# The causal mask's products of a masked attention: from half of the TensorE array each to a quarter each

## The chip, the cores and the metric

The kernel runs on all 8 cores of one Trainium2 chip, without any exchange between them. Each core computes one quarter of the output rows of one of the two sequences and repeats what it needs of the rest. The metric is the device time in microseconds of the slowest core; lower is better.

## The reference

Four transformer blocks with adaptive layer norms, one after the other, on x of shape 2 x 1024 x 128 (batch, tokens, channels). Only the third block's attention is touched by the change:

```python
h = layernorm(x) * (1 + ca) + sa                       # third block
q, k, v = split(h @ w_in.T, 3); 16 heads of 8 dims
scores = q @ k.T / sqrt(8) + slope[head] * (key - query)
scores = where(key > query, -inf, scores)              # causal
ctx = softmax(scores) @ v
x = x + ga * (ctx @ w_out.T)
```

The first block is an RWKV scan and a ternary MLP, the second a retention and a top-1 mixture of 8 experts, the third this attention and a top-2 mixture, the fourth a differential attention without a mask (for the core's own 256 queries only) and a channel mix.

## The kernel before, in words

Everything is one program per core with five instruction streams (TensorE `pe`, VectorE `dve`, ScalarE `act`, GpSimd `pool`, and the DMA queue `sp`) that meet in semaphores. Tokens are held as 8 tiles of 128. The stages of the four blocks follow each other; each waits for the one before.

The causal attention is the object `A2`: 4 units (groups of 4 heads), 1024 queries, cut in two chunks of 512 queries, so 8 sets `(unit, chunk)`. Two heads form a duo: the rows of one head's queries and keys (48 rows of bf16 parts, and a few rows for the position term and the row maximum) lie in partitions 0 to 63, those of the other in partitions 64 to 127. Two products, one for each half of the partitions, therefore stand side by side in the array, 64 rows by 128 columns each, and write two neighbouring PSUM banks, `ps[:, 2 * buffer + half, ...]`. There are three such buffers of two banks (`BUFFERS = 3`).

Two kinds of work use them. `piece(m)` (line 611) multiplies 128 queries by up to 512 keys, queries on the partitions, and VectorE reads the row maxima from it (line 1227, tile `mcol`); 64 of the pieces reach the diagonal. `scores(k)` (line 636) multiplies 128 keys by up to 512 queries, keys on the partitions, and ScalarE takes the exponential from it (line 1049); 64 of the 96 score steps hold a diagonal block. `weighted(b)` (line 652) multiplies the exponentials by the values: four products of 128 rows by 32 output partitions, one for each head, in float32, so each has two records in the trace. `turn_max` (line 621) transposes the maxima, which go over ScalarE (`copy_max`, line 1038) and GpSimd (lines 471 to 477, then DMAs at line 484) back into the rows of `qs`, for which the first `scores` of each set waits. `turn_out` (line 663) turns a finished set's result.

The order in which TensorE takes all of these is fixed ahead by `plan_rows`: in step k `scores(k)`, then the pieces that are due, then `weighted` of an earlier block. TensorE waits for a buffer until VectorE or ScalarE has read what it held three uses earlier (`buffer_free`).

The mask is added on TensorE by `both_masked` (the products at line 595), which is called once for each diagonal piece and once for each diagonal score step, 128 times in all, always behind the two products of its piece or step and in the same two banks. It adds a 128 x 128 bf16 mask (0 or -1e30) to both banks, by an identity as the stationary operand and the mask as the moving one. For each bank only the 64 rows of its own half of the array may be used, so each bank gets two products: `ident16[rows, 0, :]` is those rows of the identity and `ident16[rows, 1, :]` those rows of the identity rolled by 64, and the mask is held the same two ways. Each of the four products streams 128 columns through 64 rows by 128 columns of the array, though its stationary operand is zero in 64 of the columns.

Of the kernel before, what the change touches and what calls it, by code (L numbers as in the profile page):

```python
# [21 lines left out]
P = 128  # L22
# [47 lines left out]
HALF = 64  # L70
# [115 lines left out]
def adaln_stack(nc, x_in, wmod_in, w_in, columns_in, rows_in, expertb_in, ident_in, rope_in, rope_own_in, masks_in,  # L186
# [5 lines left out]
    with ExitStack() as ctx:  # L192
# [19 lines left out]
        ident16, mask16 = half16[:, 0:2, :], half16[:, 2:6, :].rearrange("p (w o) t -> p w o t", w=2)  # L212
# [27 lines left out]
        ps = ctx.enter_context(nc.psum_tensor("ps", [P, 8, CH], F32))  # L240
# [327 lines left out]
        def attention_products(pe, a, amid=()):  # L568
# [20 lines left out]

            def both_masked(buffer, at, which):  # L590

                for other in range(2):
                    for half in range(HALVES):
                        rows = slice(HALF * half, HALF * (half + 1))
                        last = pe.matmul(ps[:, 2 * buffer + half, at:at + P], ident16[rows, other, :], mask16[rows, which, other, :],  # L595
                                         start=False, stop=other == 1)
                return last

            def piece(m):

                i, unit, duo, qt, pc, keys = a.pieces[m]
                if m == 0 or a.last_piece[i - 1] == m - 1:
                    for name, count in loaded(a, i):
                        pe.wait_ge(s(name), count)
                use = ("piece", m)
                buffer_free(use)
                diag = a.causal and (pc + 1) * CH >= P * (qt + 1)
                at = a.duo(unit, duo)
                for half in range(HALVES):
                    rows = slice(HALF * half, HALF * half + a.max_row)  # L610
                    last = pe.matmul(ps[:, 2 * a.buffer[use] + half, 0:keys],  # L611
                                     q_stack(a, qt // a.otiles)[rows, at, qt % a.otiles * P:(qt % a.otiles + 1) * P],
                                     ks[rows, at, pc * CH:pc * CH + keys], start=True, stop=not diag)
                if diag:
                    last = both_masked(a.buffer[use], keys - P, 1)
                last.then_inc(s(n + "_mxmm"), 1)
# [6 lines left out]
            def scores(k):  # L623

                b, duo = divmod(k, DUOS)
                i, unit, qc, kt, f = a.blocks[b]
                if duo == 0 and b in a.starts:
                    pe.wait_ge(s(f"{n}_mld{i % 2}"), 16 * 6 * (i // 2 + 1))
                use = ("score", k)
                buffer_free(use)  # L630
                diag = a.causal and kt >= TPC * qc
                at = a.duo(unit, duo)
                for j in range(a.kpb):
                    for half in range(HALVES):
                        rows = slice(HALF * half, HALF * half + a.max_row + 3)
                        last = pe.matmul(ps[:, 2 * a.buffer[use] + half, j * a.qwidth + f:(j + 1) * a.qwidth],  # L636
                                         ks[rows, at, (kt + j) * P:(kt + j + 1) * P],
                                         q_stack(a, qc)[rows, at, f:a.qwidth], start=True, stop=not diag)
                if diag:
                    last = both_masked(a.buffer[use], f, 0)  # L640
                last.then_inc(s(n + "_sc"), 1)
# [1189 lines left out]
```

## Time and profile before

| | us |
|---|---|
| median of 3 runs | 679.76 (677.31, 679.76, 695.54) |
| profiled execution, whole | 678.29 |
| its span, slowest core (core 4) | 676.5 |
| spans of the 8 cores | 663.1 to 676.5 |
| TensorE, VectorE, ScalarE, GpSimd busy | 480.6, 390.7, 237.1, 108.1 |

The span runs from the first to the last instruction of a core; 1.8 us of the profiled execution lie around it. Matmul records have modelled ends, so that neighbouring ones overlap in the records; their starts are what to compare. The granted clock is the TensorE clock that the chip allowed, 1.0 being 2.4 GHz and 0.5 being 1.2 GHz.

### The profile page before, as it was taken

The page shows a single profiled execution, that of the slowest core. Times are in us where ns is not written, and L with a number is a line of the kernel's source. Part 1 is how long each engine was busy: PE and PEld are TensorE (multiplying, and loading weights), DVE is VectorE, ACT ScalarE, POOL GpSimd, SP SyncE. Part 2 cuts the span into 40 slices and gives each one's busy share as a digit, 9 for nine tenths or more (in the row PEclk, how much of TensorE's full clock was granted, in tenths as well). Part 3 has the DMA queues.
Part 4 walks back from the last instruction along what each step waited for, and adds up shares of the span by engine and source line. Part 5 has one row for each costly group of instructions (what it writes and reads, how often), then busy time and mean ns, then how long its engine had stood idle before and what let it go on. Part 6 is the DMA issues. An engine that isn't in the chain of part 4 may idle for free.

```text
span 676.5 us, 8080 instructions; the slowest of 8 cores (663.1 to 676.5 us)
## 1 busy us (share of the span) xinstructions
PE 480.6 (71%) x3060; PEld 227.6 (34%) x3060; DVE 390.7 (58%) x785; ACT 237.1 (35%) x362; POOL 108.1 (16%) x196
## 2 busy tenths in 40 slices
PE   2924767658752388898897699999745658777774
PEld 2512333355331243332332364444322213333332
DVE  5797564653543378766740345555694566878513
ACT  3511323210030144644655422222124024666572
POOL 1021111110102042211211100000040203422320
PEclk9955678769875589977976979999976556989797
DMA  8300004707048400000000515000028910000000
GB/s 232 87 1 0 0 0 91 237 4 126 0 127 193 55 2 4 2 1 2 2 2 1 194 52 174 0 0 0 17 71 223 156 17 2 2 1 3 1 2 8
DMA packets 26189, 35.34 MB, mean 52 GB/s; under 512 B 5134, under 2 KB 19158, under 8 KB 25870
## 3 DMA queue, kind: packets, MB, share of 16 engines
q1 hardware_dynamic: 23078, 34.67, 21.2%
q0 software_dynamic: 3072, 0.16, 0.3%
q8 instruction: 24, 0.39, 0.3%
q14 instruction: 15, 0.12, 0.1%
HBM read 27.39 MB, written 7.27 MB: 51 GB/s over the span
## 4 chain that ended last, share of the span: by engine, by line
PE 46%; DVE 21%; ACT 11%; issue 9%; DMA 6%; POOL 4%; SPq 2%; ACTq 0%; POOLq 0%; DVEq 0%
PE ps L652 9%; ACT work L1049 7%; DVE mcol L1227 5%; PE ps L898 4%; PE ps L889 4%; PE ps L900 4%; PE ps L636 3%; PE ps L611 3%; PE ps L663 2%; DMA qs<-mpart 2%; DVE stats L1288 2%; DVE xn L1299 2%; DMA kd<-work 2%; POOL qs L484 2%; DMA work<-gates 1%
## 5 line engine op out<-in xcount | busy, mean ns | idle before, releaser
L1227 DVE TENSOR_REDUCE mcol<-ps 128x2 f32<-128x1024 f32 (+3 forms) x160 | 165.8, 1062 | 84.1 <-PE ps L595 47.6
L1049 ACT ACTIVATE work<-ps 128x1024 f32<-128x1024 f32 (+3 forms) x160 | 136.7, 897 | 137.2 <-PE ps L636 83.4
L611 PE MATMUL ps<-ks,qs 48*128 48x512 bf16 (+4 forms) x320 | 65.5, 417 | 36.0 <-ACT work L1049 21.8
L652 PE MATMUL ps<-work 128*32 128x256 f32 (+3 forms) x896 | 87.8, 495 | 1.7 <-ACT work L1049 1.4
L636 PE MATMUL ps<-qs,ks 51*128 51x256 bf16 (+2 forms) x448 | 62.5, 336 | 34.7 <-DMA qs<-mpart 24.1
L1701 POOL TENSOR_TENSOR rstd<-var,mhalf 128x4 f32<-128x4 f32 (+1 forms) x21 | 21.7, 1035 | 273.3 <-DVE var L1294 229.7
L636 PEld LDWEIGHTS ps<-qs,ks 51*128 51x128 bf16 (+1 forms) x448 | 19.5, 100 | 96.6 <-issue 31.4
L484 POOL DMA_DIRECT2D qs<-mpart x96 | 49.9, 527 | 4.7 <-POOL mpart L477 4.7
L692 PE MATMUL ps<-ident,xn 128*128 128x128 f32 x72 | 19.6, 425 | 30.8 <-DVE xn L1299 30.2
L471 POOL CAST mpart<-mturned 16x128 bf16<-16x128 f32 (+1 forms) x16 | 4.5, 281 | 230.7 <-ACT mturned L1038 230.7
L1567 DVE TENSOR_TENSOR work<-work,ps 128x512 f32<-128x512 f32 x32 | 21.9, 685 | 32.6 <-PE ps L900 29.4
L1171 ACT ACTIVATE work<-ps 128x512 f32<-128x512 f32 x32 | 18.9, 597 | 59.3 <-PE ps L898 59.3
L595 PE MATMUL ps<-half 64*128 64x128 bf16 x512 | 38.3, 237 | 0.0
L611 PEld LDWEIGHTS ps<-ks,qs 51*128 51x128 bf16 (+1 forms) x320 | 16.5, 101 | 63.3 <-ACT work L1049 37.2
L898 PE MATMUL ps<-hT,w 128*128 128x512 f32 x64 | 34.5, 623 | 0.0
L889 PE MATMUL ps<-work,w 128*128 128x512 f32 x64 | 33.1, 599 | 1.9 <-DVE work L1578 1.9
L900 PE MATMUL ps<-hT,w 128*128 128x512 f32 x64 | 33.6, 607 | 0.0
L652 PEld LDWEIGHTS ps<-work 128*32 128x32 f32 x896 | 22.4, 116 | 25.9 <-issue 14.2
L1247 DVE RECIPROCAL rz<-ps 128x16 f32<-128x16 f32 (+1 forms) x16 | 3.7, 231 | 46.4 <-PE ps L663 46.2
L595 PEld LDWEIGHTS ps<-half 64*128 64x128 bf16 x512 | 26.8, 105 | 10.8 <-issue 5.3
L1064 ACT ACTIVATE hT<-ps,mod 128x512 f32<-128x512 f32 x14 | 10.8, 778 | 44.7 <-PE ps L692 36.7
L1077 ACT ACTIVATE work<-ps,mod 128x512 f32<-128x512 f32 x8 | 5.5, 687 | 58.2 <-PE ps L854 32.8
(257 smaller groups left out, 650.6 us busy)
## 6 DMA issues: line engine op xcount, KB each, us to landing
work<-gates SPq DMA_DIRECT2D x22, 256.0 KB, 6.3
work<-in_vpad SPq DMA_DIRECT2D x2, 2048.0 KB, 13.7
w<-in_w SPq DMA_DIRECT2D x1, 3072.0 KB, 24.7
kd<-work SPq DMA_DIRECT2D x6, 384.0 KB, 3.3
ks<-kd SPq DMA_DIRECT2D x4, 576.0 KB, 14.1
kd<-work SPq DMA_DIRECT2D x6, 256.0 KB, 3.5
work<-in_wmod SPq DMA_DIRECT2D x1, 1152.0 KB
work<-in_rope SPq DMA_DIRECT2D x1, 1024.0 KB, 5.0
```

The source lines that it names most:

```text
L484: pool.dma_start(q_stack(a, qc)[r:r + 1, at:at + DUOS, :].rearrange("r n (q t) -> r (n q) t", t=P), mpart[rows, i % 2, p, :]).then_inc(s(f ...
L595: last = pe.matmul(ps[:, 2 * buffer + half, at:at + P], ident16[rows, other, :], mask16[rows, which, other, :], start=False, stop=other == 1)
L611: last = pe.matmul(ps[:, 2 * a.buffer[use] + half, 0:keys], q_stack(a, qt // a.otiles)[rows, at, qt % a.otiles * P:(qt % a.otiles + 1) * P ...
L636: last = pe.matmul(ps[:, 2 * a.buffer[use] + half, j * a.qwidth + f:(j + 1) * a.qwidth], ks[rows, at, (kt + j) * P:(kt + j + 1) * P], q_st ...
L652: last = pe.matmul(ps[row:row + STRIP, AV_BANK, f:a.qwidth], v[:, unit // a.maps, kt + j, sl], pslots[:, k % PSLOTS, sl % HALVES, j * a.qw ...
L889: pe.matmul(ps[:, c % 2, :], w(2, "w3")[:, m * C:(m + 1) * C], arr(8)[:, (k % 2) * CH:(k % 2 + 1) * CH], start=(m == 0), stop=(m == 2 * E ...
L898: pe.matmul(ps[:, 4 + 2 * (m % 2), :], w(2, "w1")[:, m * P:(m + 1) * P], hF[:, tok(c)], start=True, stop=True).then_inc(s("h1_mm"), 1)
L900: pe.matmul(ps[:, 5 + 2 * (m % 2), :], w(2, "w2")[:, m * P:(m + 1) * P], hF[:, tok(c)], start=True, stop=True).then_inc(s("h2_mm"), 1)
L1049: act.activation(pslots[:, k % PSLOTS, :, f:CH], ps[:, buffer:buffer + 2, f:CH], ACT.Exp).then_inc(s(n + "_exp"), 1)
L1227: dve.tensor_reduce(columns[:, i % 2, :, duo, qt % a.otiles, pc], ps[:, buffer:buffer + 2, 0:keys], AX.X, ALU.max).then_inc(s(n + "_mx"), 1)
L1567: dve.tensor_tensor(product, arr(9)[:, (k % 2) * CH:(k % 2 + 1) * CH], ps[:, 5 + 2 * (m % 2), :], ALU.mult).then_inc(s("swiglu"), 1)
L1701: pool.tensor_tensor(rstd[:, tiles], var[:, tiles], mhalf[:, tiles], ALU.pow).then_inc(s("rstd"), 1)
```

## The change

The same 128 calls and the same four products in each, in the same order. Each product now names only the 64 output partitions for which its stationary operand is not zero, and only those 64 columns of the identity: the products go to the array's four quarters (rows 0-63 to partitions 0-63, rows 64-127 to partitions 64-127, rows 0-63 to 64-127, rows 64-127 to 0-63). The moving operand still has 128 columns, and the banks are the same. `stop` is now set on all four.

```diff
@@ -589,11 +589,12 @@
             def both_masked(buffer, at, which):
 
+
                 for other in range(2):
                     for half in range(HALVES):
-                        rows = slice(HALF * half, HALF * (half + 1))
-                        last = pe.matmul(ps[:, 2 * buffer + half, at:at + P], ident16[rows, other, :], mask16[rows, which, other, :],
-                                         start=False, stop=other == 1)
+                        rows, to = (slice(HALF * x, HALF * (x + 1)) for x in (half, (half + other) % 2))
+                        last = pe.matmul(ps[to, 2 * buffer + half, at:at + P], ident16[rows, other, to], mask16[rows, which, other, :],
+                                         start=False, stop=True)
                 return last
```

## Rows read from the trace of the kernel before

**Rows 1.** Cores: span and mean granted clock of each.

```profile
core 4: 676.5 us, clock 0.802
...
die 0 (median of its cores): 668.7 us, clock 0.815
die 1 (median of its cores): 670.5 us, clock 0.815
```

**Rows 2.** Who waited for the mask's products, the view of line 595.

```profile
L595 PEld LDWEIGHTS ps<-half x512: 93/96/148, 202.2 to 375.0; 64*128 64x128 bf16 x171
...
  ACT work L1049: 53.2, 36
  DVE mcol L1227: 47.6, 25
```

**Rows 3.** Busy time by stretch, core 4: causal attention's stage, and stretches of it.

```profile
core 4: us, PE busy (x) PEld busy (x) DVE busy (x) ACT busy (x) POOL busy (x), PEclk, DMA share, GB/s
229.00:382.00 153.00, 130.28 (x1315) 53.42 (x1311) 88.14 (x111) 80.45 (x114) 31.50 (x70) 0.84 0.04 12
240.00:280.00 40.00, 33.87 (x445) 16.09 (x443) 31.97 (x42) 19.46 (x33) 16.72 (x37) 0.98 0.02 3
...
280.00:300.00 20.00, 18.11 (x150) 6.48 (x148) 12.95 (x15) 10.78 (x13) 0.13 (x1) 0.74 0.00 1
```

**Rows 4.** The chain that ended last by line, from 229 to 300 us, then 300 to 380 us.

```profile
by line: DVE mcol L1227 20.5%; PE ps L652 19.9%; ACT work L1049 16.4%; PE ps L611 10.5%; PE ps L636 9.8%; issue 7.2%; PE ps L663 6.9%; PE ps L595 6.5%; ACT xn L1031 1.8%; PE ps L621 0.4%; ACT mturned L1038 0.3%; DVE negm L1233 0.2%; ACTq L1
...
by line: PE ps L652 24.3%; ACT work L1049 14.8%; issue 10.7%; PE ps L636 9.7%; PE ps L663 8.0%; PE ps L611 6.2%; POOL qs L484 5.9%; DMA qs<-mpart 5.4%; ACT xn L1031 3.0%; PE ps L595 2.5%; DVE mcol L1227 2.4%; POOL mpart L477 1.1%; POOL mres
```

**Rows 5.** Chain that ended last, 324 us: start, us, what.

```profile
323.99 0.22 PE ps L636 x2
324.21 0.11 PE ps L595 x4
324.32 1.00 PE ps L652 x8
```

**Rows 6.** The same chain: first, half-clock and last masks on it.

```profile
229.20 0.23 PE ps L595 x4
...
238.19 0.21 PE ps L595 x4
...
375.02 0.13 PE ps L595 x4
```

**Rows 7.** TensorE in order of time, 2.4 GHz, products and starts.

```profile
249.31 0.28 PE L595 MATMUL ps<-half 64*128 64x128 bf16 x4
249.43 0.33 PE L611 MATMUL ps<-ks,qs 51*128 51x384 bf16 x2
249.59 0.28 PE L595 MATMUL ps<-half 64*128 64x128 bf16 x4
249.80 0.43 PE L652 MATMUL ps<-work 128*32 128x128 f32 x8
```

**Rows 8.** The same view, 290 to 300 us: at 1.2 GHz, then at 2.4 GHz.

```profile
292.16 0.61 PE L611 MATMUL ps<-ks,qs 51*128 51x512 bf16 x2 [0.22 <-ACT work L1049]
292.70 1.93 PE L652 MATMUL ps<-work 128*32 128x512 f32 x8
...
294.97 0.64 PE L611 MATMUL ps<-ks,qs 51*128 51x512 bf16 x2
295.39 0.42 PE L595 MATMUL ps<-half 64*128 64x128 bf16 x4
...
296.36 0.39 PE L611 MATMUL ps<-ks,qs 51*128 51x512 bf16 x2
296.68 1.06 PE L652 MATMUL ps<-work 128*32 128x512 f32 x8
```

**Rows 9.** Weight loads by line: shortest, median, longest ns, for narrower stationary operands.

```profile
L652 PEld LDWEIGHTS ps<-work x896: 106/109/178, 239.8 to 656.8; 128*32 128x32 f32 x180
...
L949 PEld LDWEIGHTS ps<-work x16: 137/230/231, 533.2 to 538.9; 128*64 128x64 f32 x16
```

## Prediction, made before the changed kernel was run

> **What bounds the kernel now.** I read the cores first [rows 1]: spans lie between 663 and 676.5 us, the two dies have the same clock, so nothing is disturbed, and the slowest core is the one with the lowest clock (0.802). Next, which stage the change can reach: the view of line 595 [rows 2] shows all 512 mask products between 202 and 375 us, 128 calls of four. That is the stage of the causal attention, 153 us of the 676.5, and outside it nothing is edited. In it TensorE is busy 130.3 us, VectorE 88.1 and ScalarE 80.5 [rows 3], at a mean clock of 0.84. So TensorE is nearest to being the bound, but it doesn't bound alone: 23 us of it are idle, and the chain of waits goes back and forth. The chain's shares by line give TensorE 54% of its time from 229 to 300 us and 51% from 300 to 380 (lines 652, 611, 636, 663, 595 and 621 added up) [rows 4], 53% together; the rest are exponentials, maxima, GpSimd's and DMA's trip with the maxima, and issue. The reader is to see in [rows 5] how it looks where TensorE binds: score, mask, values, end to end with no gap.
>
> The masks themselves are a small part. On the chain stand 49 of the 128 calls, from 229.20 to 375.02 us, of 0.11 to 0.13 us each at 2.4 GHz and 0.21 to 0.23 us at 1.2 GHz (8 of the 49) [rows 6]; summed, 6.5 us. That is all there is to gain at the very most on this path, 1% of the time. Behind the last mask of a call often somebody waits: ScalarE 36 times, VectorE 25 times [rows 2]. So anything that comes ahead of the last mask product is felt by them.
>
> **What the change removes: one round in two.** A call now takes 0.11 us at full clock, and the next product starts 0.12 us after the call's first, 249.31 to 249.43 [rows 7]. 128 columns at 2.4 GHz are 0.053 us, so these are two rounds of two products side by side, and each product is one of 128 columns. After the change the four quarters hold four different stationary operands and can stream together, one round: minus 0.055 us for a call at full clock, minus 0.105 us at half clock (half of the 0.21 at 238.19 us [rows 6]). On the chain: 41 x 0.055 + 8 x 0.105 = 3.1 us. Over all 128 calls, at the stage's mean clock of 0.84 (0.065 us each), 8.3 us of TensorE time. Four column strips side by side do exist in this trace: line 652's eight records of 512 columns are two rounds of four and take 1.00 us in all [rows 5], not eight times one round.
>
> **What it adds: a change of the array's tiling, twice.** Today the mask products have the same shape in the array as the products ahead of and behind them, 64 rows by 128 columns. After the change they are 64 by 64 between neighbours of 64 by 128. The trace has no 64 by 64 product, but it has changes between other shapes. Same mode: 51 x 512 products at 1.2 GHz are followed by the mask 0.42 us later, 294.97 to 295.39 [rows 8], which is 512 columns at that clock (0.427) and no more; and a mask by a piece of the same shape after 0.12 us [rows 7]. Other mode: the same 51 x 512 product is followed by the values (128 by 32) 0.54 us later, 292.16 to 292.70 [rows 8], 0.11 us more; at 2.4 GHz 0.32 us later, 296.36 to 296.68 [rows 8] where 512 columns are 0.213, again 0.11 more; and a call of masks by the values after 0.21 us, 249.59 to 249.80 [rows 7] where one by a piece takes 0.12, 0.09 more. So a change of shape costs 0.09 to 0.12 us at either clock, much as if the array had to run empty. I take 0.10.
>
> It falls due ahead of each call (always: the piece or score step ahead is 64 by 128), and behind it where a piece or score step follows. By the order written in the program, 98 of the 128 calls are followed by one, and 30 by the values, a turned result or turned maxima, which have another shape already today and so pay their change now as later. On the chain, 49 calls have a change ahead of them; 18 are followed on the chain by a piece or score step, 16 by another shape, and 15 by ScalarE or VectorE, for which what comes behind the call doesn't count. So 49 x 0.10 + 18 x 0.10 = 6.7 us.
>
> Does it hold for 64 by 128 against 64 by 64, where the rows stay as they are? The bounds are 0 (no change of mode at all) and 0.12 us. All rows with a change of shape are near the upper end, so I take that side. Trainium skill, "TensorEngine Tiling (Array Packing)", section Key Properties: changing the tiling mode, not merely the tile, drains TensorE. By that rule the 64x64 mode is another mode than 64x128 and the price is due on both sides; the trace agrees for the shapes that it has (0.09 to 0.12 us). The same page's speedup table, taken without that rule, gives the rival with the gain, below.
>
> **The weight loads.** A load of 128 bf16 columns for the mask takes 0.096 us [rows 2], float32 loads of 32 columns 0.109 and of 64 columns from 0.137 [rows 9]. Now the mask's load is made while the product ahead still streams; behind a change of shape it would be exposed, and it is part of the 0.10 us in the rows above. If a narrower bf16 load is slower than the 128 wide one, as the 64-column row would have it, that adds up to 0.04 us ahead of each call; if not, 0. I take half: 49 x 0.02 = 1.0 us on the chain, with 0 and 2.0 as its ends. Trainium skill, "TensorE: Matmul & The Clock Gate", section Weight-path perf modes: the fast weight load wants the full 128 columns of a non-float32 operand. At its figure for a plain load, 64 columns by 1.2 per ns, a mask load would be an estimated 0.053 us plus latency; the trace can't part the two.
>
> **The sum.** Chain: -3.1 + 6.7 + 1.0 = +4.6 us. The calls off the chain get longer too and can pull TensorE onto it. All of TensorE's time grows by (128 + 98) x 0.10 - 8.3 = +14.3 us (without the load term); the share of TensorE in the stage's chain is 53%, which gives +7.6. Both counts are crude, the first too low, the second too high, as some of the changes behind a call fall into waits for a buffer. What is late next is the reader of the buffer, which hands the delay on to TensorE three uses later; 23 us idle in TensorE's stage are the cover [rows 3], but half of that is the wait for the maxima's trip. I take +5.5 us. No other engine's work changes, no DMA, no semaphore; `stop` on more products I cost at 0, between -0.5 and 0.5, as it adds no record.
>
> The base: the profiled execution took 678.29 us, 676.5 of span and 1.8 around it, 1.5 below the median of 679.76; of the runs 677.31, 678.29 and 679.76 the mean is 678.5. Forecast: 678.5 + 5.5 = 684.0 us; its own range, from +3 to +10, is 681.5 to 688.5.
>
> **The rivals.** (a) The change of shape is free between 64 by 128 and 64 by 64, for instance because the rows stay. Then only the saved round is left: -3.1 on the chain, -4.4 by the share (0.53 x 8.3), at the utmost -8.3: about 674.7 us, 670 at the lowest. For it: there is no row of this very pair. Against: every other pair of shapes pays. The Trainium skill's page "TensorEngine Tiling (Array Packing)", Theoretical Speedup, would have up to 2x for each halved dimension, which for the call is this saving of one round. (b) The change doesn't do what it says: two quarters that share the same 64 rows, or that write the same bank, do not stream together. Then the rounds stay and only the costs come: +6.7 + 1.0 = +7.7, so 686 us; with four rounds in place of two, 49 x 0.12 = 5.9 more, 692 us. Against it: line 652's four column strips share rows and bank and run abreast [rows 5]. (c) The slower side, through the clock: place, the mask-rich stretch from 240 to 280 us. There the granted clock is 0.98, while it is 0.74 from 280 to 300 us, with TensorE just as busy by the records [rows 3]. Emptying the array twice in each call, with a quarter of it at work between, leaves it working less densely, and the chip may hold the 1.2 GHz level longer. Price: 33.9 us of TensorE work x (0.98 / 0.74 - 1) = 11 us if all lies on the path, 5.5 if half does. On top of the switches that is 689.5, and up to 695 us. It decides, that is, passes 2%, once more than about 8 us are lost to the clock. What speaks against it: the stage as a whole, with its 23 us of gaps, still has 0.84 [rows 3].
> (d) Saving and cost cancel, within 1 us of 678.5.
>
> **How the numbers follow.** Chances: forecast 0.55, (a) 0.18, (b) 0.09, (c) 0.12, (d) 0.06. Predicted time 684.0 us. For 8 in 10 the range must hold the forecast's own range, the common part of (a) down to 674, (d), (b) with two rounds, and the lower half of (c): 674 to 691 us. Left out are the deep end of (a) and the upper ends of (b) and (c). About 2%, some 13.6 us, is what a measurement of this kernel can tell from no change. Slower by more needs 693.4: the upper ends of (b) and (c), 0.08. Faster by more needs 666.2, more than all the rounds that are saved; only with a clock that rises besides, 0.02. So within 2%: 0.90.
>
> **What the changed profile would show.** Line 595 with forms 64*64 and the same 512 records. If right: the four starts of a call within some 0.02 us; from the score's or piece's start to the mask's about 0.10 us more than its columns take; from the mask to a following piece 0.15 us or so at full clock, where it is 0.12 now; from the mask to the values 0.15 in place of 0.21. The stage some 5 us longer than now, all else alike. If (a): mask to piece 0.06 us, no excess ahead of the mask. If (b): starts in pairs 0.05 us apart or more. If (c): a granted clock well below 0.98 from 240 to 280 us. The prediction would be wrong if the pair of shapes costs nothing, or if the delay of those who wait for the masks adds up along all of the stage, not only where this one chain ran.

## The result, and the profile after

The changed kernel takes 706.96 us (703.10 to 707.77, five runs) against 679.76 us; the ratio of its runs to those of before is 1.040, with a 95% interval of 1.036 to 1.045. (An execution in which one die ran clearly longer than the other, at a lower clock, is left out of every ratio; such a one is the 707.77 here.) It is 27 us slower, where 5.5 us slower was forecast with a range up to 691 us.

All of it lies in the stage that the change touches. Cores of the changed kernel, as in [rows 1]: span and mean granted clock.

```profile
core 0: 701.9 us, clock 0.760
core 3: 685.2 us, clock 0.798
core 6: 699.1 us, clock 0.761
die 0 (median of its cores): 698.2 us, clock 0.768
die 1 (median of its cores): 693.8 us, clock 0.779
```

The clock of the whole span, 0.815 on both dies before, is 0.77 and 0.78 now. I cut the stage out on each core, from the first score product that waits for the maxima to the first product that turns the finished contexts for the output projection (line 873 before). Its mean over the eight cores went from 145.7 to 170.8 us, 25.1 more; the rest of the span stayed (523.8 and 524.0 us). The mean granted clock in the stage went from 0.873 to 0.715.

The slowest core of the changed kernel by stretch, answering to [rows 3] (us, then busy time and count of each engine, granted clock, DMA share, GB/s):

```profile
228.00:300.00 72.00, 70.00 (x542) 24.58 (x546) 40.81 (x55) 23.87 (x37) 17.93 (x40) 0.50 0.01 2
300.00:400.00 100.00, 88.72 (x764) 28.24 (x757) 47.52 (x55) 56.30 (x74) 13.44 (x30) 0.83 0.01 2
```

For these 72 us from the stage's start, and on to 307 us, TensorE is at 1.2 GHz without a break (0.50), where before 240 to 280 us had 0.98. The other cores differ only in when it ends: with the kernel before, the stretch of 1.2 GHz at the stage's start lasts 11 to 15 us on every core; with the changed one it lasts 36 to 87 us on seven cores, and on the eighth (core 5) one of 15 us is followed by one of 55 us. TensorE is now busy 70.0 of 72 us by the records, and VectorE, busy 32.0 of 40 us before, only 40.8 of 72. In this part TensorE is nearly alone the bound: its lines hold 84% of the chain of waits from 229 to 300 us, where they held 54% before, and VectorE's maxima the next 14%. The chain by line, and a piece of it in order of time, same core:

```profile
by line: PE ps L653 24.4%; PE ps L612 20.6%; PE ps L596 16.4%; DVE mcol L1228 13.7%; PE ps L637 13.3%; PE ps L664 7.8%; PE ps L622 1.7%; ACT work L1050 1.5%; issue 1.4%
...
243.27 0.33 PE ps L637 x2
243.60 0.25 PE ps L596 x4
```

Each call of masks (now line 596) has 0.25 us on the chain, against 0.11 to 0.13 at full and 0.21 at half clock in [rows 6], and what follows it comes on without a gap. The view of the masks' line, answering to [rows 2]:

```profile
L596 PEld LDWEIGHTS ps<-half x512: 102/123/126, 203.2 to 397.3; 64*64 64x64 bf16 x171
L596 PE MATMUL ps<-half x512: 240/310/313, 203.2 to 397.3; 64*64 64x128 bf16 x171
...
  ACT work L1050: 78.9, 47
  DVE mcol L1228: 59.5, 35
```

The form is 64*64 as meant, and a load takes 0.102 to 0.126 us (median 0.123) where the median was 0.096: narrower and slower, as the load term assumed. Waits for the masks rose from 36 and 25 to 47 and 35. Now the starts of neighbours. TensorE in order of time on core 3, at 2.4 GHz, as in [rows 7]:

```profile
306.35 0.39 PE L637 MATMUL ps<-qs,ks 54*128 54x512 bf16 x2
306.67 0.25 PE L596 MATMUL ps<-half 64*64 64x128 bf16 x4
306.85 0.39 PE L612 MATMUL ps<-ks,qs 51*128 51x512 bf16 x2
307.17 0.25 PE L596 MATMUL ps<-half 64*64 64x128 bf16 x4
307.35 0.39 PE L637 MATMUL ps<-qs,ks 54*128 54x512 bf16 x2
```

and on core 0, at 1.2 GHz:

```profile
297.46 0.39 PE L637 MATMUL ps<-qs,ks 54*128 54x256 bf16 x2
297.78 0.32 PE L596 MATMUL ps<-half 64*64 64x128 bf16 x4
298.03 0.29 PE L612 MATMUL ps<-ks,qs 51*128 51x128 bf16 x2
298.25 0.32 PE L596 MATMUL ps<-half 64*64 64x128 bf16 x4
298.51 0.40 PE L637 MATMUL ps<-qs,ks 54*128 54x256 bf16 x2
```

Ahead of a call the change of shape costs 0.32 - 0.213 = 0.11 us at full clock (512 columns) and 0.32 - 0.213 = 0.11 at half (256 columns). From the call to the next product it is 0.18 us where one round alone would be 0.055, so 0.12 to 0.13 more, and at half clock 0.25 to 0.26 where one round would be 0.107, so 0.15 more. The four starts of a call lie within 0.01 us of each other at either clock, on all cores, where those of the kernel before came in two pairs, 0.06 us apart at full clock and 0.107 at half: the four quarters do stream together. So the two mechanisms of the sum are there, with about their sizes. What the sum left out is the clock.

**How much is the clock.** The cores of one kernel run the same instructions, and differ in the clock they were granted. The stage alone, on cores 4 and 3 of the kernel before:

```profile
228.60:378.80 150.20, 127.78 (x1303) 52.02 (x1303) 88.14 (x111) 78.71 (x111) 31.50 (x70) 0.83 0.02 4
```

```profile
225.80:373.30 147.50, 124.04 (x1304) 51.21 (x1304) 88.14 (x111) 78.53 (x111) 31.36 (x70) 0.86 0.01 3
```

and on cores 3 and 6 of the changed kernel:

```profile
225.30:388.70 163.40, 147.28 (x1304) 51.58 (x1304) 88.82 (x111) 79.80 (x111) 31.36 (x70) 0.78 0.02 4
```

```profile
224.40:399.60 175.20, 162.00 (x1303) 54.58 (x1303) 89.07 (x111) 80.48 (x111) 31.36 (x70) 0.68 0.01 2
```

A line through the eight cores of each kernel has the same slope in both: the stage grows by 11.0 us (before) and 11.5 us (after) for each 0.1 of clock lost. Carried to the clock of before, 0.873, the changed kernel's stage would be 152.5 us, 6.8 more than before; the other 18.3 of the 25.1 us go with the clock. This carries the line beyond its own cores (0.675 to 0.776), which makes it uncertain by some 2 us, so the experiments have to bear it out.

### The profile page after: what moved, and what is told of

It is laid out like the page before. It is cut to its first block, busy times and chain, and to the rows that moved or that the text cites. A ratio compares the mean times of both kernels' runs of the same rounds, so it can differ in the third digit from the quotient of the medians.

```text
span 701.9 us, 8080 instructions; the slowest of 8 cores (685.2 to 701.9 us)
## 1 busy us (share of the span) xinstructions
PE 515.5 (73%) x3060; PEld 230.3 (33%) x3060; DVE 391.9 (56%) x785; ACT 238.8 (34%) x362; POOL 107.7 (15%) x196
## 4 chain that ended last, share of the span: by engine, by line
PE 50%; DVE 19%; ACT 8%; issue 8%; DMA 7%; POOL 4%; SPq 3%; POOLq 0%; ACTq 0%; DVEq 0%
PE ps L653 10%; ACT work L1050 6%; PE ps L612 5%; PE ps L637 5%; DVE mcol L1228 4%; PE ps L899 4%; PE ps L890 4%; PE ps L901 4%; PE ps L596 3%; PE ps L664 2%; DVE stats L1289 2%; DMA qs<-mpart 2%; DVE xn L1300 2%; DMA work<-gates 2%; DMA kd<-work 2%
## 5 line engine op out<-in xcount | busy, mean ns | idle before, releaser
L653 PE MATMUL ps<-work 128*32 128x256 f32 (+3 forms) x896 | 93.7, 523 | 1.6 <-ACT work L1050 1.4
L612 PE MATMUL ps<-ks,qs 48*128 48x512 bf16 (+4 forms) x320 | 69.8, 446 | 34.0 <-ACT work L1050 19.3
L637 PE MATMUL ps<-qs,ks 51*128 51x256 bf16 (+2 forms) x448 | 65.6, 349 | 28.2 <-DMA qs<-mpart 20.3
L693 PE MATMUL ps<-ident,xn 128*128 128x128 f32 x72 | 19.7, 431 | 30.1 <-DVE xn L1300 29.5
L596 PE MATMUL ps<-half 64*64 64x128 bf16 x512 | 38.0, 286 | 0.0
L596 PEld LDWEIGHTS ps<-half 64*64 64x64 bf16 x512 | 16.3, 117 | 34.4 <-issue 30.2
```

Of the source, the lines that this page charges most:

```text
L596: last = pe.matmul(ps[to, 2 * buffer + half, at:at + P], ident16[rows, other, to], mask16[rows, which, other, :], start=False, stop=True)
L612: last = pe.matmul(ps[:, 2 * a.buffer[use] + half, 0:keys], q_stack(a, qt // a.otiles)[rows, at, qt % a.otiles * P:(qt % a.otiles + 1) * P ...
L653: last = pe.matmul(ps[row:row + STRIP, AV_BANK, f:a.qwidth], v[:, unit // a.maps, kt + j, sl], pslots[:, k % PSLOTS, sl % HALVES, j * a.qw ...
```

## The experiments

Theory 1: at an equal clock the changes of shape cost some 6.5 us, and the rest is lost because the calls leave the array working less densely and the chip grants less clock. Theory 2: the changes of shape cost all of it, and the clock has no price. Theory 3: any longer path on TensorE would cost as much. All edits are to the kernel before, in `both_masked`, unless said otherwise. The edits of e4, e6, e7 and e9 are to the changed kernel.

The stage's numbers of all of them come from one profiled execution each (means of eight cores). In e1, e5 and e6 that execution was the shortest of its kernel (698.07, 676.00 and 690.98 us), so the time ratio, which rests on several, is the firmer figure.

```
                                     time ratio, 95%          stage us  clock  at 0.873  us at 1.2 GHz  us at 0.81  at equal levels
before                               1                          145.7   0.873   145.7        37.2           0            0
after: quarters                      1.040 (1.036 to 1.045)     170.8   0.715   152.5        97.7           0          +6.2
e1 whole array, two rounds           1.029 (1.021 to 1.038)     160.2   0.806   152.2        54.8        20.8          +7.4
e2 masks of before, twice            1.000 (0.997 to 1.003)     149.0   0.902   151.1        20.2        24.8          +6.6
e3 no masks                          1.004 (1.000 to 1.008)     151.0   0.732   137.7        78.8         6.0          -8.2
e4 quarters, twice                   1.040 (1.033 to 1.046)     164.6   0.791   153.6        60.6        23.4          +9.8
e5 one round, shape of before        1.008 (1.004 to 1.011)     145.2   0.835   142.3        45.7         6.4          -3.7
e6 quarters in first 512 queries     1.022 (1.009 to 1.036)     162.2   0.745   148.1        83.3           0          +2.1
e7 quarters in second 512 queries    1.008 (1.003 to 1.012)     154.4   0.814   148.5        46.4        30.1          +3.4
e8 before, and a warm start          1.003 (0.997 to 1.008)     144.5   0.893   146.6        30.8           0          +0.7
e9 quarters, and a warm start        1.040 (1.034 to 1.046)     168.2   0.736   152.9        89.2           0          +6.2
e10 shorter masks                    1.002 (0.999 to 1.005)     145.3   0.867   144.5        38.8           0          -1.0
e11 shorter masks, and a warm start  0.999 (0.996 to 1.001)     143.9   0.881   144.9        34.2           0          -0.9
```

The column at 0.873 is the line through the eight cores of that kernel. The next two say what the mean clock is made of: the time in the stage at 1.2 GHz, and at a third level, 0.81, that no core of before, after, e9, e10 or e11 has anywhere. Cores 0, 1, 6 and 7 of e2 have it for some 50 us, up to 281 to 284 us; core 0, from 230 to 282 us:

```profile
230.00:282.00 52.00, 48.39 (x744) 27.83 (x740) 38.52 (x51) 21.97 (x36) 17.66 (x40) 0.81 0.02 3
```

Nothing in the traces ties it to the masks: it comes and goes on pairs of cores (0 and 1, 2 and 3, and so on), stands in the earlier blocks too, and shows only in e1 to e8, which ran on one chip, while e9 to e11 ran on another. The time ratios compare with the kernel before on the same chip; the stage's numbers compare with a trace of it that has none of this level, and on the chip of e1 to e8 it was not traced. There, over the executions behind the ratios, its mean clock of the whole span was 0.80, where its profiled execution above had 0.81. So a mean clock of e1 to e8 is not to be read alone.

The last column mends that. One fit over all 104 cores of the 13 kernels, with a length of its own for each kernel, gives 0.31 us of stage for each us at 1.2 GHz and 0.08 us for each at 0.81, and misses a core by 0.6 us (root mean square); the column is each kernel's own length less that of before. By it the quarters cost 6.2 us at equal levels, and the 60.5 us more at 1.2 GHz cost 18.8. That is a second count of the 6.8 and 18.3, and close to them.

**e1, the whole array in two rounds.** The same changes of shape, but as much streaming as before and all 128 rows at work.

```diff
-                for other in range(2):
-                    for half in range(HALVES):
-                        rows = slice(HALF * half, HALF * (half + 1))
-                        last = pe.matmul(ps[:, 2 * buffer + half, at:at + P], ident16[rows, other, :], mask16[rows, which, other, :],
-                                         start=False, stop=other == 1)
+                for half in range(HALVES):
+                    last = pe.matmul(ps[:, 2 * buffer + half, at:at + P], ident16[:, 0, :], mask16[:, which, 0, :],
+                                     start=False, stop=True)
```

> Each call's four products become two of 128 rows by 128 columns (full identity, unrolled mask), one for each bank: the same two changes of the array's shape around each call as with the quarters, but two rounds as before, each through the whole array. Theory 1 (the clock: of the 27 us about 6.5 are the changes of shape at an equal clock, the rest is the granted clock, 0.72 in place of 0.87 in the attention's stage, because the array works less densely): the stage's clock comes back to 0.82 or more, and the kernel takes +8 to +16 us over the one before (687 to 695 us). Theory 2 (the changes of shape alone cost the 27 us, the clock is a by-product without a price): +27 us and the saved round on top, 707 to 715 us, whatever the clock.

Measured: 699.01 us, 1.029, above the 8 to 16 us of theory 1 (2.9% of 682.7 is 20 us) and below the 27 us and more of theory 2; the clock, 0.806, is short of the 0.82 of theory 1, and the level of 0.81 accounts for 0.024 of what is lost. Three cores of this one run, core 0, core 2 and core 6, the stage alone:

```profile
227.60:382.20 154.60, 140.03 (x1063) 48.82 (x1063) 88.59 (x111) 80.00 (x111) 31.36 (x70) 0.85 0.02 4
```

```profile
229.00:399.60 170.60, 158.90 (x1064) 52.89 (x1064) 89.12 (x111) 80.53 (x111) 31.36 (x70) 0.72 0.02 4
```

```profile
221.00:374.10 153.10, 138.48 (x1063) 48.63 (x1063) 88.56 (x111) 79.75 (x111) 31.37 (x70) 0.87 0.02 4
```

Same instructions, 17 us apart, with 0.87 and 0.72 of clock. Core 6 has the mean clock of before without any carrying of a line, and none of the third level: its stage is 7.4 us longer than the mean of before. The changes of shape are those of the quarters in size too: 0.11 us extra ahead of a call and 0.11 behind it, at either clock. Longer calls than the quarters', yet faster: theory 2 falls.

**e2, the masks of before, each added twice.** The loop runs over `n in range(4)` with `other = n % 2`: eight products in place of four, no change of shape. The mask added is -2e30.

> The masks of before, each added twice (-2e30 in place of -1e30, the softmax is the same): 8 products of 64 rows by 128 columns in each call, four rounds, no change of shape. TensorE's time grows by 128 x 0.11 to 0.13 us = 14 to 17 us, about as much as the quarters add at 2.4 GHz. Theory 1: the clock stays at 0.87 or rises, and the kernel takes +6 to +10 us (685 to 689 us). Theory 3 (any longer TensorE path costs this much, whatever it is made of): +20 us or more.

Measured: 682.37 us, 1.000. Not even the 6 us that theory 1 gave it. The stage is 3.3 us longer at a clock of 0.902, higher than before. At an equal clock it would be 5.4 us longer (6.6 at equal levels), about what the changes of shape cost; here less time at 1.2 GHz (20.2 us for 37.2) gives it back, and in the time nothing is seen. Theory 3 falls.

**e3, no masks at all.** The calls are left out, so the attention isn't causal.

> The mask's products are left out, so the attention is not causal and the maxima are other numbers; everything else is as before. It gives what the masks cost in all. By the chain, 6.5 us less (672 us), if the clock in the stage stays at 0.87. Theory 1 in its strong form (mask products are what keeps the array dense) has the clock fall and the time stay or rise; theory 2 has 6 to 8 us less.

Measured: 686.52 us, 1.004 (1.000 to 1.008). The stage alone on core 5:

```profile
226.90:378.10 151.20, 124.41 (x823) 36.18 (x823) 87.99 (x111) 77.82 (x111) 31.37 (x70) 0.72 0.01 2
```

481 product records fewer in it than on core 3 of the kernel before, the same 124 us of TensorE busy, 3.7 us longer: at 0.72 of clock. This is the strong form of theory 1: 128 calls of work that cost the stage 8 us at an equal clock are free, since the clock that they keep up pays for them. The 8 us are carried far from this run's cores (0.72 to 0.75), whose own line leaves them uncertain by more than their size; the fit over all kernels gives 8.2. And without masks the numbers in the attention are others, which these runs don't part from the missing work. (The level of 0.81 also stood on cores 4 and 5 from 496 to 656 us, outside the stage: part of the time of this execution, 688.10 us, is that.)

**e4, the quarters, each added twice.** The loop of e2 with the quarters' operands.

> The quarters of the changed kernel, each added twice: 8 products of 64 by 64, two rounds, the same two changes of shape in each call. Against the changed kernel TensorE has 128 x 0.055 to 0.11 us = 7 to 14 us more. If the clock falls because the array stands empty at each change of shape, more work between the changes lifts it, and the time is that of the changed kernel or less (700 to 707 us). If a quarter of the array counts as too little work, or if only the path counts, it is 4 to 12 us more (711 to 719 us).

Measured: 709.87 us, 1.040, the ratio of the quarters once. The second round is free, with 60.6 us at 1.2 GHz in place of 97.7; the stage is even 6 us shorter in the profile (164.6 against 170.8), which the ratio over all runs does not repeat. It is the first branch of what was expected, the time of the changed kernel.

**e5, one round in the shape of before.** Only the first pair of each call, with an identity as the moving operand, so that nothing is masked.

```diff
-                for other in range(2):
-                    for half in range(HALVES):
-                        rows = slice(HALF * half, HALF * (half + 1))
-                        last = pe.matmul(ps[:, 2 * buffer + half, at:at + P], ident16[rows, other, :], mask16[rows, which, other, :],
-                                         start=False, stop=other == 1)
+                for half in range(HALVES):
+                    rows = slice(HALF * half, HALF * (half + 1))
+                    last = pe.matmul(ps[:, 2 * buffer + half, at:at + P], ident16[rows, 0, :], ident16[rows, 0, :],
+                                     start=False, stop=True)
```

> Each call has only its first two products of 64 rows by 128 columns (an identity in place of the mask, so nothing is masked; the second pair is left out): one round as with the quarters, no change of the array's shape. Known so far, mean clock of the cores in the attention's stage: 0.87 before, 0.90 with masks twice, 0.73 with none, 0.72 with quarters. Theory 1a (the clock is lost by the emptying at each change of shape): here it stays at 0.85 or above, and the kernel takes -3 us, 676 us. Theory 1b (the clock is lost because the quarters put less work into the array, the saved round itself): here it falls to 0.75 to 0.8 and the kernel takes 0 to +6 us.

Measured: 685.26 us, 1.008. This is the sharpest comparison with the quarters: two products of 64 by 128 put as much work into the array as four of 64 by 64, in one round each. The stage is 145.2 us at 0.835, against 170.8 at 0.715: 25.6 us between them, and the changes of shape are the difference (and that nothing is masked here). Against before, the saved round buys 3.4 us at an equal clock (the 3.1 of the prediction) and takes 8.5 us more at 1.2 GHz, which gives most of it back: 145.2 and 145.7 us of stage. The clock lies between those of 1a (0.85 or more) and 1b (0.75 to 0.8), the time in the range of 1b, so both hold in part.

How the loss of clock divides between the two depends on which is taken first. Time at 1.2 GHz in the stage: 37.2 us before, 45.7 with the saved round alone (e5), 54.8 with changes of shape alone (e1), 97.7 with both. Alone they add 8.5 and 17.6 us, together 60.5. Neither is the cause by itself; the quarters do both at once, and why the two together take so much more is not shown.

**e6 and e7, quarters in half of the calls.** `both_masked` gets a fourth argument, `i < a.units` or `i >= a.units`; where it is false, `to = slice(0, P)`, which is the masks of before. 64 calls each.

> Quarters in the 64 calls of the first 512 queries' sets, the products of before in the 64 of the second. The price of the changes of shape at an equal clock is half of 6.5 us. Theory 1 with the loss at the stage's start (in the profile of the changed kernel the clock is at 1.2 GHz from 228 to 300 us on the slowest core, and it was back at 0.97 from 240 us before): nearly all of the clock's loss stays, +18 to +24 us. If the clock is lost evenly over the calls, or if the changes of shape are all of the cost: half, +12 to +14 us.

> The other half: quarters only in the 64 calls of the second 512 queries' sets. Theory 1 with the loss at the start: the clock rises near 245 us as before, and only +3 to +7 us are left. Evenly lost, or changes of shape alone: +12 to +14 us.

Measured: 695.48 us, 1.022, whose interval is too wide for a verdict at 2%, and 687.32 us, 1.008. The stages are 16.5 and 8.7 us longer, together 25.2, about the 25.1 of both. At an equal clock it is 2.4 and 2.8 us (2.1 and 3.4 at equal levels), about evenly shared as the calls are. The time at 1.2 GHz is not: 46.1 us more with the first half of the calls, 9.2 us more with the second, where a good part of the lower mean clock is the level of 0.81 (30.1 us of the stage). In the first half masks stand behind every piece and score step, in the second the steps on the first 512 keys have none. So the expectation that nearly all of the clock's loss lies with the first half came out for the clock, and for e7's time (about 5 us, within its 3 to 7); e6, 13 to 15 us, stayed below its 18 to 24.

**e8 and e9, a warm start.** Ahead of the first score step, in the wait for the first maxima:

```diff
+            for _ in range(18 if a.causal else 0):
+                pe.matmul(ps[:, AV_BANK, :], ident[:], hT[:, 1:1 + CH], start=True, stop=True)
             for k, items in enumerate(a.rows_beside):
```

> The kernel of before, with 18 extra float32 products of 128 rows by 128 by 512 columns, whose result nobody reads, in the 17 to 19 us in which TensorE waits for the trip of the first maxima (208 to 228 us). If the array's activity is what sets the clock, the stage now begins at 2.4 GHz where it ran at 1.2 GHz up to 248 us (core 0): the stage is 3 to 8 us shorter, 672 to 677 us in all. If the products run over the end of the wait, that is lost again in part. A theory in which the clock in the stage is no cause but a by-product has 0 us or a loss.

> The changed kernel (quarters in all 128 calls) with the 18 extra float32 products of run e8 in TensorE's wait for the first maxima, so that the stage begins at 2.4 GHz. If the loss is that the clock doesn't rise at the stage's start (the deficit of the first calls keeps itself up), the clock of the stage comes back to 0.8 or more and half or more of the 27 us goes: 685 to 693 us. If the quarters' calls let the clock fall again from 2.4 GHz by themselves, it is 700 to 706 us. If the changes of shape were the cost at any clock, 707 us.

The extra products do what they are for. Run e8, TensorE on core 4 in order of time:

```profile
209.90 0.38 PE L621 MATMUL ps<-ident,negm 128*16 128x128 f32 x1 [2.51 <-DVE negm L1235]
210.07 18.31 PE L676 MATMUL ps<-hT,ident 128*128 128x512 f32 x36
229.13 0.39 PE L636 MATMUL ps<-qs,ks 54*128 54x512 bf16 x2 [0.76 <-DMA qs<-mpart]
```

They end just ahead of the first scores, and from 229 to 248 us this core has a clock of 0.82 where it had 0.67 before:

```profile
229.00:248.00 19.00, 14.51 (x193) 7.28 (x193) 14.02 (x21) 5.77 (x9) 4.48 (x10) 0.82 0.01 2
```

That gave 1.2 us of stage and nothing in the time, 682.29 us, 1.003 (0.997 to 1.008). VectorE is busy 14.0 of these 19 us, 14.1 before, and likely holds the pace there; that is not tested. With the quarters, run e9 on core 6, from the extra products on:

```profile
220.00:228.00 8.00, 7.11 (x17) 2.83 (x15) 0.00 (x0) 0.00 (x0) 0.07 (x1) 1.00 0.89 111
228.00:240.00 12.00, 10.34 (x107) 4.04 (x107) 8.27 (x13) 3.59 (x5) 1.40 (x4) 0.63 0.01 1
240.00:300.00 60.00, 58.77 (x443) 20.38 (x443) 32.47 (x42) 20.28 (x33) 16.55 (x36) 0.50 0.01 2
```

It starts at 1.00 and is at 0.50 for all of 240 to 300 us, with TensorE busy 58.8 of 60 us by the records. On all eight cores the clock falls to 1.2 GHz within some 5 us of the first score product. It does fall early in e8 too, but there it is back after 3 to 14 us; with the quarters this stretch lasts 31 to 88 us on seven cores, and on core 1 one of 11 us is soon followed by one of 55. 703.29 us, 1.040: nothing is won. The quarters keep the clock down; a low start is not the cause.

**e10 and e11, shorter masks.** The products are sorted so that both of a pair write the same 64 outputs; where the block has nothing to mask in 64 of its columns, that pair streams the other 64 only. Shape as before, 192 columns for 256. Run e11 adds the warm start.

```diff
+                for to in range(2):
+                    lo, hi = (0, HALF) if which == 0 and to == 0 else (HALF, P) if which == 1 and to == 1 else (0, P)
+                    for half in range(HALVES):
+                        rows, other = slice(HALF * half, HALF * (half + 1)), half ^ to
+                        last = pe.matmul(ps[:, 2 * buffer + half, at + lo:at + hi], ident16[rows, other, :],
+                                         mask16[rows, which, other, lo:hi], start=False, stop=to == 1)
```

> The array's shape of before (64 rows by 128 columns, no change of shape), but sorted so that both products of a pair write the same 64 output partitions, and the pair whose half of the 128 x 128 block has nothing to mask in 64 of its columns streams only the other 64: 192 columns for each call where there were 256 and with the quarters 128. By TensorE's path 128 x 0.027 = 3.4 us less at most, 1 to 2 on the chain: 677 us. By the clock it works less densely, so part or all of it is given back: -2 to +3 us.

> Run e10's masks with run e8's extra products ahead of the stage, to keep the clock: if the clock at the start is what takes e10's gain back, this is the best of all, -2 to -5 us against the kernel before; if not, within 2 us of it.

Measured: 678.84 us, 1.002 (0.999 to 1.005) and 676.73 us, 0.999 (0.996 to 1.001). The shorter masks save 1.2 us of stage at an equal clock and nothing in the time; with the warm start the stage is 1.8 us shorter than before, within the noise of the whole, where 2 to 5 us less were expected at best. No version here beats the kernel before by a measurable amount.

## Why the prediction was wrong, by its own steps

- What bounds the kernel: right for the kernel before, with TensorE on about half of the chain (54% and 51% make 52% together, not 53; that moves the sum by 0.1 us). It was taken over for the kernel after, where TensorE has 84% of the chain from 229 to 300 us.
- The saved round, 3.1 us on the chain: borne out, 3.4 us (e5, at an equal clock).
- The changes of shape, 0.10 us each on both sides: borne out for this pair of shapes ahead of the call, 0.11, and somewhat too small behind it, 0.12 to 0.15. Where the values follow, the prediction let the call get shorter, 0.15 us to their start; it is 0.18. The Trainium skill, "TensorEngine Tiling (Array Packing)", section Key Properties, says that changing the mode drains the engine; the trace agrees for 64 by 128 against 64 by 64.
- The load term: its direction was right, 0.102 to 0.126 us for 0.096. Its share in the measured 0.11 can't be parted.
- The sum of these, +5.5 us: 6.8 us at an equal clock, 6.2 at equal levels. The mechanisms were right and the sizes near.
- The step that failed is the one that the sum didn't have: the granted clock was left at its level before, and its loss stood as rival (c) with a chance of 0.12. It came true, and was too small there as well: 5.5 to 11 us from one stretch of 40 us falling to 0.74. The runs showed 18.3 us (18.8 by levels), with the time at 1.2 GHz in the stage up from 37.2 to 97.7 us, and 79 us of it without a break on the slowest core. I had read the 0.84 of the whole stage, gaps included, as a sign that the clock holds; e5 and e3 show that it hangs on the work that the masks do: one round less brings 8.5 us more at 1.2 GHz, no masks at all 41.6.
- Rival (a), a free change of shape, and (b), quarters that don't stream together, are excluded by the rows above: 0.11 us extra ahead of each call, and four starts within 0.01 us.
- The range ended at 691 us for the same reason: its upper end took half of (c).

What stays open: the split between clock and changes of shape rests on the spread between cores and on the fit over all kernels, which agree; no run holds the clock fixed, and the nearest to it is core 6 of e1, 7.4 us at an equal clock. Why the clock falls so far when a round is saved and the shape changed as well is not shown. Nor was it tried whether fewer changes of shape, with several calls in one, would make the quarters pay.

## What to carry to other kernels

Before a product is made smaller, look at what the array does around it: a product of another shape than its neighbours pays 0.11 us or more on each side here, together more than a round of 128 columns saves at either clock, and where TensorE sets the pace with short products, what it no longer does can cost it the clock. Price a TensorE change at both levels of the clock, over the whole stage, and give the lower one a real chance when the change takes work out of the array or adds empty time to it. Read the spread between cores of one run: with the same instructions and different clocks they give the price of the clock for nothing. Count the time at each level and not only the mean clock, and trace the kernel before again on the chip of the experiments.

## What the runs showed that I had not expected

- Work on TensorE can be free or better: the masks twice cost nothing (1.000, 0.997 to 1.003), and no masks at all were no faster (1.004), as the clock in the stage went 0.732, 0.873, 0.902 for none, one and two times the masks.
- At 1.2 GHz TensorE is busy 97% of the time by the records (70.0 of 72 us) and the clock still doesn't rise: the busy share of the records did not foretell the level.
- One price of the clock fits all versions, whatever the masks looked like: 0.31 us of stage for each us at 1.2 GHz. Taken by the mean clock it looks less alike, 7.5 to 13.6 us for each 0.1.
- There is a third level of the granted clock, 0.81, seen on one of the chips only, and there on pairs of cores, with the other pairs of the same die free of it (e5: cores 0 and 1 in the stage, 2 and 3 not). Its price is small, 0.08 us of stage for each us.
